# Expert stage over 39 expert-sorted blocks of rows instead of all experts over all tokens, with SiLU by tanh and unrolled loops

**Trace summary.** One profiled execution on the slowest core, in us unless ns is written; L12 is line 12 of the kernel. 1 busy time (PEld: TensorE's weight loads), 2 busy tenths in 40 slices (PEclk: granted clock), 3 DMA queues, 4 the chain that ended last, 5 costly groups with the idle time before them and its releaser, 6 DMA issues.

```text
span 420.4 us, 10143 instructions
## 1 busy us (share of the span) xinstructions
PE 391.6 (93%) x3382; PEld 377.9 (90%) x3382; DVE 242.4 (58%) x822; ACT 223.1 (53%) x698; POOL 143.2 (34%) x198
## 2 busy tenths in 40 slices
PE   0877788899999999999999999999999999999997
PEld 0767677799999999999999999999999999999997
DVE  3454754687368736874578637873687376323321
ACT  1032354177456755486348644774567645765442
POOL 2137200374026511453037303740255115700640
PEclk9988999599999999999999999999999999999999
DMA  8920010020001100110002000200011000200000
GB/s 259 341 80 2 22 37 2 0 49 12 1 2 38 34 2 2 23 46 0 0 9 59 0 0 0 47 22 0 0 34 34 0 0 20 52 0 2 14 0 14
DMA packets 15306, 13.24 MB, mean 31 GB/s; under 512 B 3377, under 2 KB 12849, under 8 KB 15281
## 3 DMA queue, kind: packets, MB, share of 16 engines
q1 hardware_dynamic: 14416, 12.15, 10.6%
q10 hardware_dynamic: 864, 0.76, 0.7%
HBM read 7.13 MB, written 1.05 MB: 19 GB/s over the span
## 4 chain that ended last, share of the span: by engine, by line
PE 75%; DVE 17%; issue 3%; DMA 1%; ACT 1%; DVEq 1%; POOL 1%; SPq 0%; ACTq 0%; POOLq 0%
PE bY L803 19%; PE bH L781 6%; PE bH L783 6%; PE bH L782 6%; PE bS L803 5%; PE bA L759 3%; PE bA L758 3%; PE bH L817 2%; PE bA L757 2%; PE bS L726 2%; PE bT L703 2%; PE bT L704 1%; PE bT L705 1%; DMA x_all<-xT 1%; DVE p L919 1%
## 5 line engine op out<-in xcount | busy, mean ns | idle before, releaser
L564 ACT ACTIVATE hf<-bH,b1s 128x256 f32<-128x256 f32 x256 | 101.2, 479 | 41.1 <-PE bH L783 41.1
L803 PE MATMUL bY<-w2s,hf 128*128 128x128 f32 x768 | 96.4, 276 | 0.0
L803 PEld LDWEIGHTS bY<-w2s,hf 128*128 128x128 f32 x768 | 90.7, 192 | 0.0
L781 PE MATMUL bH<-xhi,w1hi 128*128 128x256 f32 x256 | 77.9, 304 | 0.2 <-ACT hf L564 0.2
L783 PE MATMUL bH<-xhi,w1lo 128*128 128x256 f32 x256 | 72.0, 281 | 0.0
L782 PE MATMUL bH<-xlo,w1hi 128*128 128x256 f32 x256 | 71.7, 280 | 0.0
L1168 DVE SCALAR_TENSOR_TENSOR acc<-bY,comb,acc 128x128 f32<-128x128 f32 x80 | 24.3, 345 | 53.0 <-PE bY L803 53.0
L781 PEld LDWEIGHTS bH<-xhi,w1hi 128*128 128x128 f32 x256 | 48.5, 189 | 1.4 <-ACT hf L564 0.4
L782 PEld LDWEIGHTS bH<-xlo,w1hi 128*128 128x128 f32 x256 | 48.6, 190 | 0.2
L783 PEld LDWEIGHTS bH<-xhi,w1lo 128*128 128x128 f32 x256 | 48.1, 188 | 0.0
L408 POOL TENSOR_TENSOR nrs<-nve,cst 128x2 f32<-128x2 f32 x8 | 5.7, 707 | 124.6 <-DVE nve L1113 124.6
(11 more groups left out here) (183 smaller groups left out, 808.8 us busy)
## 6 DMA issues: line engine op xcount, KB each, us to landing
stack<-split SPq DMA_DIRECT2D x144, 32.0 KB, 2.0
w1raw<-w SPq DMA_DIRECT2D x8, 256.0 KB, 6.9
w2s<-w SPq DMA_DIRECT2D x8, 256.0 KB, 6.7
x_all<-xT SPq DMA_DIRECT2D x2, 512.0 KB, 5.2
out<-ob SPq DMA_DIRECT2D x8, 128.0 KB, 1.8
W<-weights SPq DMA_DIRECT2D x1, 512.0 KB, 7.4
b2r<-b ACTq DMA_DIRECT2D x1, 512.0 KB, 9.1
W<-weights SPq DMA_DIRECT2D x1, 384.0 KB, 7.2
```

Of the source, the lines that this page charges most:

```text
L564: act.activation(hf[:, e % 2, k, :], bH[k // 2][:, (k % 2) * TOK:(k % 2 + 1) * TOK], ACT.Relu, bias=b1s[:, e, k:k + 1]).then_inc(mo_r.sem, 1)
L781: pe.matmul(hk, w1hi[:, e, wk], xhi[:, :], start=True, stop=False)
L803: mm = pe.matmul(y_bank(e)[:, t * P:(t + 1) * P], hf[:, e % 2, k, t * P:(t + 1) * P], w2s[:, e, k, :], start=(k == 0), stop=(k == HB - 1))
```

**Timings so far.**

- median time: 423.8 us
- the profiled execution's own time: 422.47 us
- its span: 420.4 us
- granted TensorE clock, mean over the span: 0.98
- busy: TensorE / VectorE / ScalarE / GpSimd: 391.6 / 242.4 / 223.1 / 143.2 us
- chain that ended last: TensorE / VectorE: 75% / 17%
- expert matmuls, busy: first layer / second layer: 221.6 / 127.7 us
- ReLU of the first layer, 128x256 from PSUM, ScalarE: 479 ns each
- copy of 128x384 from PSUM, ScalarE: 500 ns each
- moved by DMA: 13.24 MB
- DMA rate in the first 23 us: 303 GB/s
- from issue to landing, 32 KB between places in SBUF: 2.0 us

**Task.**

```python
def _mlp(x, w1, b1, w2, b2):
    return jax.nn.silu(x @ w1 + b1) @ w2 + b2
...
    out = _mlp(out, f1w1, f1b1, f1w2, f1b2) + xf
...
def _L1_ffn_ref(x, W_router, W1, b1, W2, b2):      # E, C, H = 8, 128, 512
    logits = x_flat @ W_router
    probs = jax.nn.softmax(logits, axis=-1)
    topk_p, topk_i = jax.lax.top_k(probs, 2)
    topk_p = topk_p / topk_p.sum(axis=-1, keepdims=True)
    combine = (jax.nn.one_hot(topk_i, E) * topk_p[..., None]).sum(axis=1)
    for e in range(E):
        h = jax.nn.relu(x_flat @ W1[e] + b1[e])
        y = h @ W2[e] + b2[e]
        out = out + combine[:, e:e + 1] * y
    return out.reshape(B, T, C)
...
x = x + _L0_conv_ref(_gn(x), ...)
t = _to_tokens(x)
t = t + _L1_attn_ref(_ln_t(t), ...)
t = t + _L1_ffn_ref(_ln_t(t), ...)
```

**Patch.** MO is no longer a part of every step. After AT of an image, each token's two copies of its normalized row (128 values and a number that says where its result goes) are sent by indirect DMA to a table in HBM with one region of 2,048 rows for each expert; a row's place is found by a running count with small matmuls. The table, 8.4 MB, is first filled with zeros. Four times (after images 2, 4, 6 and 7) a chain of some twenty small VectorE instructions (`table`) works out which blocks of 128 rows are full, or last, and writes expert and row of each block. 39 blocks then run: load 128 rows, transpose, split in high and low, three fp32r matmuls of 512 columns against the expert's weights, bias on VectorE, four transposes, ReLU on ScalarE, four fp32 matmuls, bias, and an indirect DMA of the result rows to HBM. Thirteen blocks stand in steps 4 to 7, and 26 in step 8, four slots apart. At the end all results are read back and added with their shares in 32 instructions. SiLU is z(1+tanh(z/2))/2 with the half folded into the next weights, in place of exp, add, reciprocal and multiply. The loop is written out, and `keep_warm` runs in steps 0 to 3 alone, with 2 matmuls a slot in place of 6 where AT is present.

```diff
-WARM_AT = 6
+WARM_AT = 2
+TABLES = {2: (0, 5), 4: (5, 13), 6: (13, 21), 7: (21, 39)}
+BLOCKS = 39
+EARLY = 13
+ROWS_IN = 8
+ROWS_OUT = 4
...
+def schedule():
+    begins = {0: (4, 4), 1: (4, 8), 2: (4, 12), 3: (5, 4), 4: (5, 10)}
+    for n in range(4):
+        begins[5 + n] = (6, 1 + 4 * n)
+        begins[9 + n] = (7, 1 + 4 * n)
+    for b in range(13, BLOCKS):
+        begins[b] = (8, 1 + 4 * (b - 13))
+    plan = {}
+    for b, (step, s) in begins.items():
+        if b == TABLES[TABLE_OF[b]][0]:
+            plan.setdefault((step, s - 1), []).append(("X", b))
+        plan.setdefault((step, s), []).append(("H", b))
+        if b > 0:
+            plan.setdefault((step, s + 1), []).append(("Y", b - 1))
+        plan.setdefault((step, s + 2), []).append(("T", b))
+        if TABLE_OF.get(b + 1) == TABLE_OF[b]:
+            plan.setdefault((step, s + 3), []).append(("X", b + 1))
...
+            sp.wait_ge(su_zero, 2)
+            sp.dma_start(rows_in.rearrange("(p r) c -> p (r c)", p=P).rearrange("p (z n) -> p z n", z=ZEROS),
+                         zero.unsqueeze(1).broadcast_to([P, ZEROS, EXPERTS * REGION * ROW // P // ZEROS]))\
+              .then_inc(su_rows, 16)
...
+            def rows_of(b):
...
+                    sp.wait_ge(tb_ready, 1 + list(TABLES).index(i))
+                    sp.wait_ge(rt_sent[i], SENT_N[i])
+                row = sp.value_load(tab_r[i][0:1, n:n + 1], min_val=0, max_val=EXPERTS * REGION - P)
+                if b >= ROWS_IN:
+                    sp.wait_ge(mo_out.of(b - ROWS_IN), mo_out.done(b - ROWS_IN))
+                sp.dma_start(xb[:, b % ROWS_IN, :], rows_in[bass.ds(row, P), :]).then_inc(mo_in.of(b), 16)
...
+                if s == 16:
+                    pool.wait_ge(rt_slot.sem, rt_slot.nth(i))
...
+                    for t in range(TILES):
+                        for k in range(PICKS):
+                            pool.indirect_dma_start(
+                                out=rows_in, out_offset=bass.IndirectOffsetOnAxis(ap=slot[:, i, k, t:t + 1], axis=0),
+                                in_=lnx[:, i * TILES + t, k, :], in_offset=None, bounds_check=EXPERTS * REGION - 1,
+                                oob_is_err=False).then_inc(rt_sent[SENT[i]], 16)
...
-                    act.activation(ez[:, :], zc[:, :], ACT.Exp, scale=-1.0)\
-                       .then_inc(l0_ez.sem, 1)
+                    act.activation(zt[:, :], zz[:, :], ACT.Tanh, scale=0.5)\
+                       .then_inc(l0_zt.sem, 1)
...
+            def mo_part(step, s):
+                for what, b in PLAN.get((step, s), ()):
+                    two = b % 2
+                    if what == "X":
+                        if b == EARLY:
+                            pe.wait_ge(at_k.sem, at_k.before(IMAGES))
+                        elif 2 <= b < EARLY:
+                            pe.wait_ge(mo_yb.sem, mo_yb.nth(b - 2))
+                        pe.wait_ge(mo_in.of(b), mo_in.done(b))
+                        pe.transpose(x_bank(b)[:, 0:P], xb[:, b % ROWS_IN, 0:C], ident).then_inc(mo_x.sem, 1)
+                    if what == "H":
...
+                        e = experts[b] = expert(pe, b)
+                        pe.wait_ge(mo_xl.sem, mo_xl.nth(b))
+                        hi = w1hi[:, bass.ds(e, 1), :].rearrange("p a n -> p (a n)")
+                        lo = w1lo[:, bass.ds(e, 1), :].rearrange("p a n -> p (a n)")
+                        pe.matmul(bH[:, :], xhi[:, two, :], hi, start=True, stop=False)
+                        pe.matmul(bH[:, :], xhi[:, two, :], lo, start=False, stop=False)
+                        pe.matmul(bH[:, :], xlo[:, two, :], hi, start=False, stop=True).then_inc(mo_h.sem, 1)
+                    if what == "T":
+                        pe.wait_ge(mo_hb.sem, mo_hb.nth(b))
+                        for k in range(HB):
+                            mm = pe.transpose(bU[:, k * P:(k + 1) * P], h[:, two, k * P:(k + 1) * P], ident)
+                        mm.then_inc(mo_t.sem, 1)
+                    if what == "Y":
+                        e = experts.pop(b)
+                        if b > 0:
+                            pe.wait_ge(mo_yb.sem, mo_yb.nth(b - 1))
+                        pe.wait_ge(mo_r.sem, mo_r.nth(b))
+                        for k in range(HB):
+                            mm = pe.matmul(bY[:, P:2 * P], hT[:, two, k, :],
+                                           w2s[:, bass.ds(e, 1), k, :].rearrange("p a c -> p (a c)"),
+                                           start=(k == 0), stop=(k == HB - 1))
+                        mm.then_inc(mo_y.sem, 1)
...
-                    if mo is None:
+                    if step < 4:
                         keep_warm(WARM_L0 if at is None else WARM_AT)
...
-                    dve.tensor_scalar(za[:, :], ez[:, :], 1.0, None, ALU.add).then_inc(l0_za.sem, 1)
-                    dve.wait_ge(l0_za.sem, l0_za.nth(i))
-                    dve.reciprocal(zr[:, :], za[:, :]).then_inc(l0_zr.sem, 1)
...
+                    dve.scalar_tensor_tensor(out=zs[:, :], in0=zt[:, :], scalar=1.0, in1=zz[:, :],
                                              op0=ALU.add, op1=ALU.mult).then_inc(l0_zs.sem, 1)
...
+                if s == 16:
+                    if i in TABLES:
+                        table(i)
...
+            for c in range(IMAGES * TILES // CHUNK):
+                dve.wait_ge(co_in[c], 16 * PICKS)
+                for t in range(c * CHUNK, (c + 1) * CHUNK):
+                    dve.scalar_tensor_tensor(out=t2[:, t, :], in0=back[:, t, 0, :], scalar=tw[:, t, 0:1], in1=t2[:, t, :],
+                                             op0=ALU.mult, op1=ALU.add).then_inc(co_one.sem, 1)
```

More of the change, by code:

```diff
@@ L39 @@
 SCALE = DK ** -0.5
-SLOTS = 17
-TAIL = 11
 KZ = 2
-RES_AT = 3
 WARM_L0 = 12
-WARM_AT = 6
+WARM_AT = 2
 STACKED = 3
 QHI, QLO, KHI, KLO = range(4)
-LOW = 80.0
+PICKS = 2
+ROW = C + 1
+TOKENS = IMAGES * TOK
+REGION = TOKENS
+SPAN_BLOCKS = REGION // P
+TABLES = {2: (0, 5), 4: (5, 13), 6: (13, 21), 7: (21, 39)}
+BLOCKS = 39
+TABLE_OF = {b: i for i, (lo, hi) in TABLES.items() for b in range(lo, hi)}
+LAST = IMAGES - 1
+EARLY = 13
+ZEROS = 24
+NB = 18
+ROWS_IN = 8
+ROWS_OUT = 4
+CHUNK = 4
 C_ID = 0
@@ L83, in before, with __init__, of, done @@
         return i * self.per
-def first(i):
-    return isinstance(i, int) and i == 0
-def hybrid_block(nc, xT, consts, weights, cols, rows, agents, w_router, w1, b1, w2, b2, out):
+class Ring:
+    def __init__(self, ctx, nc, name, size):
+        self.sems = [ctx.enter_context(nc.semaphore(f"{name}{n}")) for n in range(size)]
+        self.size = size
+    def of(self, b):
+        return self.sems[b % self.size]
+    def done(self, b):
+        return 16 * (b // self.size + 1)
+    def total(self, n, count):
+        return 16 * len(range(n, count, self.size))
+def schedule():
[15 more added lines that the diff above has]
+            plan.setdefault((step, s + 3), []).append(("X", b + 1))
+    step, s = begins[BLOCKS - 1]
+    plan.setdefault((step, s + 3), []).append(("Y", BLOCKS - 1))
+    return plan
+PLAN = schedule()
+STEPS = IMAGES + 1
+SLOTS = {step: max([17] + [s + 1 for at, s in PLAN if at == step]) for step in range(STEPS)}
+def hybrid_block(nc, xT, consts, weights, cols, rows, agents, w_router, w1, b1, w2, b2, rows_in, rows_out, out):
     ctx = ExitStack()
@@ L212, in hybrid_block @@
         ta = sb("ta", [P, TILES])
[L213 to L225, removed]
+        tw = sb("tw", [P, IMAGES * TILES, PICKS])
@@ new lines, in hybrid_block @@
+        pick = sb("pick", [P, PICKS, TILES, EXPERTS])
+        hot = sb("hot", [P, TILES, EXPERTS], BF16)
+        place = sb("place", [P, TILES, EXPERTS])
+        taken = sb("taken", [P, IMAGES, EXPERTS])
+        chosen = sb("chosen", [P, PICKS, TILES, EXPERTS])
+        slotf = sb("slotf", [P, PICKS, TILES])
+        slot = sb("slot", [P, IMAGES, PICKS, TILES], U32)
+        fge = sb("fge", [P, EXPERTS, SPAN_BLOCKS])
+        ffull = sb("ffull", [P, EXPERTS])
+        fnew = sb("fnew", [P, EXPERTS])
@@ L282, in hybrid_block, with x_bank, blocks_of, run @@
         V_SLOT = {h: S_SLOT[h] + 3 for h in range(HEADS)}
[L284 to L296, removed]
         def due(plan, s):
             return [h for h in range(HEADS) if plan[h] == s]
[L303 to L311, removed]
+        def x_bank(b):
+            return bY if b < EARLY else bL
+        def blocks_of(what, step, s):
+            return [b for stage, b in PLAN.get((step, s), ()) if stage == what]
+        def run(step_part):
+            for step in range(STEPS):
+                l0 = step if step < IMAGES else None
+                at = step - 1 if step >= 1 else None
+                step_part(step, l0, at)
+        def expert(eng, b):
+            i = TABLE_OF[b]
+            n = b - TABLES[i][0]
+            return eng.value_load(tab_e[i][0:1, n:n + 1], min_val=0, max_val=EXPERTS - 1)
+        SENT = {}
+        for i in range(IMAGES):
+            SENT[i] = min(n for n in TABLES if n >= i)
```

(101 more changed lines are left out.)

501 lines of the change are left out of this document (264 added, 237 removed).

**Forecast.** TensorE was taken to bound the steady steps before, chains of waits after: 315 us until the last AT begins, 100 for 26 blocks, 5 for the last AT and 18 for the end sum to 438 us, range 403 to 475.

**Effect.** The changed kernel takes 623.87 us, the median of ten runs (613.51 to 636.6), beside 423.96 us before on the same chips: 1.47 times the time. Its runs spread more than those of before, and the mean granted clock goes with them: 613.51 us at 0.733, 636.6 us at 0.685. The profiled execution took 631.06 us, its span is 629.2 us.

A forecast was written before the change was run, and what follows sets the result against it.

The forecast's parts named there:

- the prediction's sum: TensorE work of the 39 blocks: 2.2 us each, 85 us in all, against 210 us of expert work before.
- The chain of the blocks: After the last AT begins, 26 blocks run on one chain at some 3.8 us each, 100 us.
- The last scatter, the reading back and adding, and the store: At the kernel's end, after the blocks: these together add 18 us.
- TensorE's own work for a block: Three matmuls 0.7 us, five transposes 0.55, four fp32 matmuls 0.92: 2.2 us a block.
- The direction: Whole kernel: slower by over 0.5% was given chance 0.64, faster by over 0.5% 0.32, within 0.5% 0.04.
- about 30 us: A step of L0 and AT alone falls from 37.0 us to this; seven such steps bring 210 us.
- the counts: The running counts that find each row's place in the table: 8 us in the whole sum.
- 25 us for thirteen blocks among the attention: Thirteen blocks placed within the seven steps of L0 and AT add about 25 us.
- 12 for four tables: Four tables of dependent small instructions add 12 us before the last AT begins.
- 14 for the first blocks' waits: The first blocks of a table wait for scatter and reload: 14 us before the last AT begins.
- the last AT shares their slots and adds 5: The last AT runs in the slots of the final 26 blocks and adds only 5 us.
- The strongest way to the other side: Blocks of steps 4 to 7 fit TensorE's waits, reloads and tables are hidden: some 35 us vanish, kernel 403 us.

**Why the prediction was wrong.**

**The main cause.** Before the change the expert work was nearly free; after it a smaller amount of expert work is paid for in full, and more. Before, it was 26 us of TensorE work a step, but a steady step took 44.7 us with it, and a step of L0 and AT without any expert work takes 35.2 us in the changed kernel with its two start-up costs repaired: 9.5 us for 26, because another image's expert matmuls filled the waits of the attention chain. These are windows of the kernel before, its step 1 without experts and its step 2 with them (length, then busy time of TensorE, its weight loads, VectorE, ScalarE and GpSimd, granted clock, DMA share, GB/s):

```profile
46.40:83.40 37.00, 30.59 (x262) 27.18 (x260) 22.98 (x77) 14.99 (x55) 5.09 (x7) 0.86 0.08 17
83.40:127.40 44.00, 44.00 (x383) 43.12 (x382) 28.56 (x98) 26.81 (x87) 16.21 (x23) 1.00 0.07 15
```

In step 1 TensorE pauses 6.4 us, part of its work is idle matmuls, and the clock is 0.86; in step 2 it has no pause, and the clock is full. No run took the experts out of the kernel before; by its own step 1, which has the old SiLU, they cost 44.7 - 37.0 = 7.7 us a step.

After the change the 39 blocks need 85 us of TensorE by the prediction's sum, and about 102 us by the trace, which has 2.6 us a block, but that work is exposed. With both repairs in place the kernel took 377.7 us with the blocks left out and 555.2 us with them: some 100 us of TensorE work cost 177.6 us. The other 68.7 us come from the steps' start: with the split of queries and keys put ahead of the four scatters on GpSimd, and six idle matmuls a slot in nearly all of steps 1 to 8, the kernel fell from 623.9 to 555.2 us. From one kernel to the next the medians go 424.0 before, 377.7 without blocks, 555.2 with blocks, 623.9 with stall and lost clock too: 46.3 us less, 177.6 more, 68.7 more. The fastest runs give 47.7 less, 179.0 more and 59.9 more, so the part of the blocks is firm, and that of stall and clock is 60 to 69 us.

**What held.** Step 0 was to end near 46 us and did, at 46.4. The chain of the blocks was summed to 3.8 us a block from matmul spacings and eviction times; from 531.99 to 609.03 us the results of 21 blocks leave, 20 periods in 77.04 us, 3.85 us each. One period in the chain of waits:

```profile
544.54 0.49 PE bH L881
545.04 0.23 PE bH L882
545.26 0.23 PE bH L883
545.49 0.89 PE bY L895 x8
...
546.38 0.67 PE bU L887 x4
...
547.08 0.60 ACT hT L655
547.67 0.18 ACT xhi L652
...
547.95 0.30 DVE xlo L1291
```

The chain's sum is right in part because its errors cancel: the three matmuls took 0.95 us for 0.7, the halves of the split 0.48 for 0.6, the ReLU 0.60 for 0.65. The last scatter, the reading back and adding, and the store were put at 18 us and took 17.5 us. TensorE's own work for a block was put at 2.2 us, and the trace has 2.6: 3.84 us from block to block, less a pause of 1.23 us. The direction was forecast rightly, and so was that shedding TensorE work frees no time by itself when the steps become chains of waits.

**Where it failed first: "about 30 us" for a step of L0 and AT alone.** Steps 2 and 3 took 50.7 us. The prediction subtracted from the 37 us of such a step before the change the reciprocal and add of the old SiLU and two thirds of the idle matmuls, and put nothing for a stall or a lower clock. The trace of before held a warning: its step 1 had six of them a slot, and still a mean granted clock of 0.86, not 1.00. Two things were missed. The scatters stand ahead of the split in GpSimd's order, so the 16 sends behind the split come 5 us later, and TensorE stands 6.5 us at the start of the step; with the split first this wait is gone. After that pause the clock is at 1.2 GHz and stays there through the attention, although TensorE is busy without a gap (windows view of the changed kernel, 25 us of step 3):

```profile
155.00:180.00 25.00, 25.00 (x120) 22.88 (x121) 7.04 (x21) 10.30 (x36) 0.72 (x1) 0.50 0.09 19
```

With both repaired a step takes 35.3 to 35.5 us, so 30 was too low by 5 even then. The profiled execution, 629.2 us long, misses the 438 us by 191 (the median by 186). Steps 1 to 3 make 62 us of it: 155.1 us against three times 30 and 3 for the counts.

**Second: 25 us for thirteen blocks among the attention, 12 for four tables, 14 for the first blocks' waits.** With the stall and the clock repaired the blocks cost 5.3 us each there (223.3 us for steps 4 to 7 with them, 153.9 without), 69 us in all, against 25 for the blocks and 14 for the waits of the first ones. A block's wait also holds the attention behind it in TensorE's queue; the chain of waits of the changed kernel shows it for the first block, whose transpose waited for its rows until 216.39 us with the attention's matmuls right behind it. A table costs the following step 6.4 us (41.6 against 35.2). TensorE's waits for the reloaded first rows are 58 us in the trace of the changed kernel, up to 21.6 us at a time, and 34 us in that of both repairs. Steps 4 to 7 are 74 us of the miss (249.9 us against 176); 27 of them are stall and clock again, as these steps take 223.3 us with both repaired, 30 are the blocks, and the other 17 are the step itself, 35 us for 30, and the tables.

**Third: "the last AT shares their slots and adds 5".** That AT is a whole pass: from its split to its last scatters it took 51 us with no block near it. In the changed kernel 80.5 us went by from the last split until the results of five of its 26 blocks had left, for which the prediction had 24. From the last split to the end it was 177.7 us against 123, the last 55 us of the miss. The strongest way to the other side, blocks that fit into TensorE's waits, was the reverse of what happened.

**SiLU by tanh** shows no cost in the trace: tanh took 412 ns where exp had taken 431 ns, the reciprocal of 1.76 us is gone, and the trace has one table load before and one after. No run undid it alone. The Trainium skill, ScalarE: Activation LUTs, section "Table sets: the hidden batching unit", puts exp and tanh in one table set, which agrees with the single load.

**What stays open.** How the 68.7 us divide between stall and clock has no single answer, as either repair changes what the other is worth (alone 45.9 and 3 us by the medians). Whether the blocks could be made to fill the attention's waits, with their own loads issued early and their waits ordered apart, was not tried. No run put the loop back either; instruction loading moved 0.47 MB after the change and 0.33 before, and step 0, during which the 8.4 MB of zeros are written, took 46.4 us as before.

**What to carry to other kernels.**

Work of a busy engine that fills the waits of another chain is paid for only in part; before it is taken out or made smaller, ask what the step takes without it, because that is the floor. Work that is put back in blocks with a reload, a split and two hand-overs of their own costs its chain and not its matmuls (here 3.85 us for 2.6), and in an in-order queue it makes what stands behind it wait as well. And a slow new instruction should not stand ahead of the one small instruction that starts the next step's transfers.

**What the runs showed of the hardware.**

Unbroken matmuls do not always bring the clock back. In the changed kernel, after a wait of 6.5 us, TensorE was busy 25.00 of 25.00 us at a granted clock of 0.50, and the same with six bf16 matmuls of 128 columns among the attention's in each slot; the attention is made of fp32 matmuls, many with 16 columns. Where the wait was taken away and the same idle matmuls were there, the same slots ran at 1.00, TensorE busy 9.96 of 10.00 us; with the wait taken away but only two idle matmuls a slot in steps 1 to 3, steps 2 and 3 ran at 0.58. How the pause and the missing idle matmuls share in this is not shown. The Trainium skill, TensorE: Matmul & The Clock Gate, section "Part 1: The HAM clock gate (the "warmup" mystery)", says that the engine is throttled by default and that activity releases it. The low clock after the pause agrees with it, but a busy record without gaps was not enough here to get it back, and the measurement decides.

Where the clock was at 1.00 in the stage of the blocks alone, TensorE paused 1.23 us in every 3.84 us, and the clock stayed at 1.00 for 80 us.

An indirect DMA of 128 rows held GpSimd 0.97 to 1.04 us in most cases, and the next one began 0.30 us later; from issue to landing a scatter took 2.4 us (median). A send of 32 KB by SyncE took 0.60 us of its queue, so that sixteen of them are 10 us ahead of whatever is issued next.
